# The last of four late tanh rounds in wide form, with three expert tiles inside it, and the first expert tile moved forward

## The diff under test

In the last late round VectorE adds the bias into the ring for up to four pieces, and ScalarE makes their tanh in one instruction of 128 x 2048, in place; the ring is used as three slots of four pieces there (20 groups, of four or three pieces). That round holds the expert tiles 5, 6 and 7 where it held 5 to 8; tile 8 follows it. The second late round holds the first tile's `up` earlier and its `down` inside; VectorE takes the first tile's rows ahead of the routing of the second group. The steps of the last group's softmax and routing stand one expert tile earlier in every program.

```diff
--- before.py
+++ after.py
@@ -327,6 +327,7 @@
         feat_done = sem("feat_done")
 
         h_ready = sem("h_ready")
+        sums_ready = sem("sums_ready")
         h_used = sem("h_used")
         rho_ready = sem("rho_ready")
         rho_out = sem("rho_out")
@@ -376,8 +377,12 @@
         ORDER = [(r, c, j) for r in range(TR) for c in range(DC) for j in range(4) if 4 * r + j < TI]
         ROUND = len(ORDER)
         HALF = R // 2
-        EARLY = 9
-        ROUND_AT = [0, 4, 8]
+        ROUND_AT = [0, 4, 7]
+        WIDE = [(k, c, r, len([j for rr, cc, j in ORDER if (rr, cc) == (r, c)])) for k, r, c in
+                ((i, r, c) for i, (r, c, j) in enumerate(ORDER) if j == 0)]
+
+        def wide_slot(q):
+            return 4 * (q % 3)
 
 
         FUSED = [(4, 1, 0, 0, 0, 0), (5, 1, 0, 1, 0, 1), (6, 2, 0, 2, 1, 1), (8, 4, 1, 0, 1, 1), (12, 1, 2, 0, 1, 1),
@@ -680,8 +685,14 @@
                     col = txt_bias[:, c, tt:tt + 1] if isinstance(tt, int) else txt_bias[:, c, bass.ds(tt, 1)]
                     nc.scalar.activation(ring[:, k % RING, :], feat_t[:, u, c, :], ACT.Tanh, bias=col).then_inc(h_ready, 1)
 
+            def wide_rows(q0, q1):
+                for q in range(q0, q1):
+                    act.wait_ge(sums_ready, q + 1)
+                    h = ring[:, wide_slot(q):wide_slot(q) + WIDE[q][3], :]
+                    nc.scalar.activation(h, h, ACT.Tanh).then_inc(h_ready, WIDE[q][3])
+
             def front_plain(i):
-                j, l = i + 1, i + 2
+                j, l, m = i + 1, i + 2, i + 3
                 ffn_up_silu(i)
                 ffn_exp(i)
                 att_exp(l, 0)
@@ -779,25 +790,31 @@
             attend_exp(1)
             tanh_rows(L, 1, 10, 24)
             attend_gates(1)
-            tanh_rows(L, 1, 24, 52)
+            tanh_rows(L, 1, 24, 54)
             picks_exp_of(1)
-            tanh_rows(L, 1, 52, 68)
+            tanh_rows(L, 1, 54, 60)
             gelu(0)
-            tanh_rows(L, 1, 68, ROUND)
-            for it in range(2, IT):
-                tanh_rows(L, it, 0, 14)
-                for k in range(4):
-                    gelu(4 * it - 7 + k)
-                    tanh_rows(L, it, 18 * k + 14, min(18 * k + 32, ROUND))
+            tanh_rows(L, 1, 60, ROUND)
+            tanh_rows(L, 2, 0, 14)
+            for k in range(4):
+                gelu(k + 1)
+                tanh_rows(L, 2, 18 * k + 14, min(18 * k + 32, ROUND))
+            wide_rows(0, 4)
+            gelu(5)
+            wide_rows(4, 10)
+            gelu(6)
+            wide_rows(10, 16)
+            gelu(7)
+            wide_rows(16, len(WIDE))
+            gelu(8)
             gelu(9)
+            attend_exp(2)
             gelu(10)
-            attend_exp(2)
+            attend_gates(2)
             gelu(11)
-            attend_gates(2)
             gelu(12)
-            gelu(13)
             picks_exp_of(2)
-            for m in range(14, MOE_TILES):
+            for m in range(13, MOE_TILES):
                 gelu(m)
 
         @block.vector
@@ -1510,6 +1527,19 @@
                 dve.wait_ge(y_added, m + 1)
                 nc.vector.tensor_scalar(row_out[par], row_out[par], row_gate[:, slot], None, ALU.mult).then_inc(y_ready, 1)
 
+            def wide_sums(q0, q1):
+                n0 = (UNITS * IT - 1) * ROUND
+                for q in range(q0, q1):
+                    k, c, r, n = WIDE[q]
+                    if q < 3:
+                        dve.wait_ge(h_used, n0 + 4 * q + 4)
+                    else:
+                        dve.wait_ge(h_used, n0 + RING + WIDE[q - 3][0] + WIDE[q - 3][3])
+                    for j in range(n):
+                        tt = (IT - 1) * TI + (L * NTU // NTB * M + 4 * r + j)
+                        v = nc.vector.tensor_scalar(ring[:, wide_slot(q) + j, :], feat_t[:, L, c, :], txt_bias[:, c, tt:tt + 1], None, ALU.add)
+                    v.then_inc(sums_ready, 1)
+
             L = UNITS - 1
             attend_scores(0)
             attend_dots(0)
@@ -1526,44 +1556,60 @@
             post(1)
             post_rows(1)
             post_rows_t(1)
-            route_picks(1)
-            route_gates(1)
-            route_places(1)
             dve.wait_ge(bias_y_in, 16)
             dve.wait_ge(tiles_ready, 1)
             take_rows(0)
+            route_picks(1)
+            route_gates(1)
             take_rows(1)
+            route_places(1)
             lay_tiles(1)
             take_rows(2)
+            take_y(0)
             rho_round(L, 1)
-            take_y(0)
-            for m in range(1, EARLY):
+            for m in range(1, 4):
                 take_rows(m + 2)
-                if m == 4:
-                    rho_round(L, 2)
-                if m == 8:
-                    rho_round(L, 3)
                 take_y(m)
+            take_rows(6)
+            wide_sums(0, 2)
+            rho_round(L, 2)
+            wide_sums(2, 3)
+            take_y(4)
+            wide_sums(3, 5)
+            take_rows(7)
+            wide_sums(5, 8)
+            take_y(5)
+            wide_sums(8, 11)
+            take_rows(8)
+            wide_sums(11, 14)
+            take_y(6)
+            wide_sums(14, 17)
+            take_rows(9)
+            wide_sums(17, len(WIDE))
+            rho_round(L, 3)
+            take_y(7)
+            take_rows(10)
+            take_y(8)
+            attend_scores(2)
             take_rows(11)
+            attend_dots(2)
             take_y(9)
-            attend_scores(2)
             take_rows(12)
-            attend_dots(2)
+            post(2)
             take_y(10)
             take_rows(13)
-            post(2)
+            post_rows(2)
+            post_rows_t(2)
             take_y(11)
             take_rows(14)
-            post_rows(2)
-            post_rows_t(2)
-            take_y(12)
-            take_rows(15)
             route_picks(2)
             route_gates(2)
             route_places(2)
+            take_y(12)
+            take_rows(15)
+            lay_tiles(2)
             take_y(13)
             take_rows(16)
-            lay_tiles(2)
             take_y(14)
             take_y(15)
             take_y(16)
@@ -1744,6 +1790,7 @@
 
             def tanh_rows(u, it, k0, k1):
 
+                wide = isinstance(u, int) and isinstance(it, int) and u * IT + it == UNITS * IT - 1
                 n0 = (it + u * IT) * ROUND
                 for k in range(k0, k1, 4):
                     m = min(4, ROUND - k)
@@ -1753,7 +1800,11 @@
                     for kk in range(k, k + m):
                         r, c, j = ORDER[kk]
                         last = c == DC - 1 and 4 * (r + 1) + j >= TI
-                        v = mm(pr[32 * j:32 * j + 32, :], window[:, c, 31 - r:63 - r], ring[:, kk % RING, :],
+                        slot = kk % RING
+                        if wide:
+                            q = WIDE.index(next(w for w in WIDE if w[0] <= kk < w[0] + w[3]))
+                            slot = wide_slot(q) + kk - WIDE[q][0]
+                        v = mm(pr[32 * j:32 * j + 32, :], window[:, c, 31 - r:63 - r], ring[:, slot, :],
                                start=r == 0 and c == 0, stop=last)
                     v.then_inc(h_used, m)
 
@@ -1991,41 +2042,53 @@
             rho_turn(1)
             tanh_rows(L, 1, 4, 36)
             rows4_turn(1)
-            tanh_rows(L, 1, 36, 44)
+            tanh_rows(L, 1, 36, 40)
+            turn_rows(0)
+            tanh_rows(L, 1, 40, 44)
             router(1)
-            tanh_rows(L, 1, 44, 52)
-            ranks(1)
-            tanh_rows(L, 1, 52, 60)
+            tanh_rows(L, 1, 44, 48)
             pe.wait_ge(experts_in, 16 * E)
-            turn_rows(0)
             up(0)
             turn_rows(1)
-            tanh_rows(L, 1, 60, ROUND)
+            tanh_rows(L, 1, 48, 56)
+            ranks(1)
+            tanh_rows(L, 1, 56, 64)
             up_next(0)
+            tanh_rows(L, 1, 64, 72)
             down(0)
-            for it in range(2, IT):
-                for k in range(4):
-                    m = 4 * it - 7 + k
-                    a = 20 * k
-                    tanh_rows(L, it, a, a + 8)
-                    up_next(m)
-                    tanh_rows(L, it, a + 8, min(a + 16, ROUND))
-                    if k == 3:
-                        tanh_rows(L, it, a + 16, ROUND)
-                    down(m)
-                    if k < 3:
-                        tanh_rows(L, it, a + 16, a + 20)
+            tanh_rows(L, 1, 72, ROUND)
+            for k in range(4):
+                m = k + 1
+                a = 20 * k
+                tanh_rows(L, 2, a, a + 8)
+                up_next(m)
+                tanh_rows(L, 2, a + 8, min(a + 16, ROUND))
+                if k == 3:
+                    tanh_rows(L, 2, a + 16, ROUND)
+                down(m)
+                if k < 3:
+                    tanh_rows(L, 2, a + 16, a + 20)
+            for k in range(3):
+                m = k + 5
+                a = 24 * k
```

(27 more changed lines are left out.)

## The program it belongs to

```python
# second cross attention: features are the layer-normed rows
txt_proj = einsum('btd,de->bte', textual_features, Ws)
feat_proj = einsum('bfd,de->bfe', features, W)
h = tanh(txt_proj[:, None, :, :] + feat_proj[:, :, None, :] + b)   # 2 x 1024 rows x 154 texts x 256
rho = einsum('bftd,d->bft', h, w[:, 0])
...
# mixture of experts
router_probs = softmax(x_flat @ router_w.T)
top_k_probs, top_k_idx = top_k(router_probs, 2)
top_k_probs = top_k_probs / (top_k_probs.sum(axis=-1, keepdims=True) + 1e-08)
cw = (one_hot(top_k_idx, E) * top_k_probs[..., None]).sum(axis=1)
for e in range(8):
    h = new_gelu(x_flat @ w1[e].T + b1[e])          # 256 -> 1024
    output = output + cw[:, e:e + 1] * (h @ w2[e].T + b2[e])
```

## Where the time went without the edit

| what | us |
|---|---|
| time before, median of three runs | 1466.34 |
| the profiled execution, its own time | 1465.36 |
| its span in the profile | 1463.6 |
| TensorE busy | 1221.3 (83%) |
| ScalarE busy | 1033.4 (71%) |
| VectorE busy | 988.1 (68%) |
| GpSimd busy | 204.2 (14%) |

### One profiled run, no edit

One profiled execution on the slowest core, in us unless ns is written; L12 is line 12 of the kernel. 1 busy time (PEld: TensorE's weight loads), 2 busy tenths in 40 slices (PEclk: granted clock), 3 DMA queues, 4 the chain that ended last, 5 costly groups with the idle time before them and its releaser, 6 DMA issues.

```text
span 1463.6 us, 25616 instructions
## 1 busy us (share of the span) xinstructions
PE 1221.3 (83%) x8562; PEld 768.9 (53%) x8562; DVE 988.1 (68%) x2395; ACT 1033.4 (71%) x1750; POOL 204.2 (14%) x202
## 2 busy tenths in 40 slices
PE   5577777799888888988879888876679899899997
PEld 2356555454544445545445443331235567789996
DVE  3579998879999979999997998856541104511111
ACT  0223432499999979999979999999899996223331
POOL 1010111101011010110101102100330101322222
PEclk9578988799999989999998999887779999999998
DMA  6970000000000000000000000007223334466662
GB/s 211 347 219 1 0 0 0 0 1 4 1 4 3 0 12 1 2 2 0 2 6 7 3 1 3 3 1 298 101 74 122 97 105 124 146 186 177 177 181 66
DMA packets 49508, 98.41 MB, mean 67 GB/s; under 512 B 6920, under 2 KB 39304, under 8 KB 42760
## 3 DMA queue, kind: packets, MB, share of 16 engines
q1 hardware_dynamic: 40680, 88.17, 17.8%
q0 software_dynamic: 7152, 8.53, 3.4%
q10 hardware_dynamic: 1584, 0.53, 0.2%
HBM read 67.74 MB, written 30.28 MB: 67 GB/s over the span
## 4 chain that ended last, share of the span: by engine, by line
PE 34%; DVE 30%; ACT 22%; issue 9%; POOL 2%; DMA 1%; ACTq 1%; DVEq 0%; SPq 0%; POOLq 0%
ACT arena L681 18%; PE pa L1954 8%; PE pf L1974 7%; PE pr L1756 5%; PE pf L1701 2%; DVE arena L1120 2%; DVE arena L1133 2%; DVE arena L1078 2%; PE pf L1742 2%; DVE arena L942 2%; PE pf L1719 2%; DVE arena L1109 2%; PE pa L1645 1%; DVE arena L1082 1%; DVE arena L1135 1%
## 5 line engine op out<-in xcount | busy, mean ns | idle before, releaser
L681 ACT ACTIVATE arena<-arena 128x512 f32<-128x512 f32 x1248 | 775.8, 716 | 47.3 <-PE pr L1756 24.4
L1756 PE MATMUL pr<-arena 128*32 128x512 f32 x2496 | 354.0, 655 | 68.9 <-ACT arena L681 64.5
L1756 PEld LDWEIGHTS pr<-arena 128*32 128x32 f32 x2496 | 64.1, 113 | 245.0 <-ACT arena L681 170.2
L765 ACT ACTIVATE arena<-pa,arena 128x128 f32<-128x128 f32 x312 | 87.8, 377 | 137.2 <-PE pa L1954 136.7
L1954 PE MATMUL pa<-arena 128*128 128x128 f32 x1248 | 151.3, 280 | 12.6 <-ACT arena L765 8.8
L1954 PEld LDWEIGHTS pa<-arena 128*128 128x128 f32 x1248 | 148.8, 197 | 22.7 <-issue 16.7
L1974 PE MATMUL pf<-arena 128*128 x624 | 144.0, 383 | 0.7 <-issue 0.7
L1974 PEld LDWEIGHTS pf<-arena 128*128 128x128 f32 x624 | 116.4, 191 | 23.3 <-issue 7.7
L1495 DVE TENSOR_SCALAR arena<-arena 128x1 int32<-128x1 f32 x39 | 6.0, 154 | 149.4 <-PE pf L1941 149.4
L1509 DVE TENSOR_TENSOR arena<-pf,arena 128x256 f32<-128x256 f32 x39 | 16.6, 425 | 125.4 <-PE pf L1974 118.6
L587 POOL DMA_INDIRECT out<-arena x39 | 60.8, 1558 | 278.3 <-DVE arena L1511 263.2
(11 more groups left out here) (276 smaller groups left out, 1827.1 us busy)
## 6 DMA issues: line engine op xcount, KB each, us to landing
arena<-in_w SPq DMA_DIRECT2D x47, 1024.0 KB, 13.2
rows_d<-arena SPq DMA_DIRECT2D x1, 17028.0 KB, 60.9
arena<-rows_d SPq DMA_DIRECT2D x39, 132.0 KB
arena<-in_x SPq DMA_DIRECT2D x2, 1024.0 KB, 12.4
rho_d<-arena SPq DMA_DIRECT2D x64, 20.0 KB
arena<-rho_d SPq DMA_DIRECT2D x4, 320.0 KB, 3.4
arena<-in_mask SPq DMA_DIRECT2D x2, 616.0 KB, 9.8
arena<-in_w_up_t SPq DMA_DIRECT2D x1, 1024.0 KB, 9.8
```

Source lines behind the costliest of these rows:

```text
L681: nc.scalar.activation(ring[:, k % RING, :], feat_t[:, u, c, :], ACT.Tanh, bias=col).then_inc(h_ready, 1)
L765: v = nc.scalar.activation(hid_t[m % 2][:, n], hid_acc[:, n], ACT.Gelu_apprx_tanh, bias=bias_up[:, bass.ds(e * FC + f, 1)])
L1756: v = mm(pr[32 * j:32 * j + 32, :], window[:, c, 31 - r:63 - r], ring[:, kk % RING, :], start=r == 0 and c == 0, stop=last)
```

## Forecast, written ahead of the run

The prediction took ScalarE to bound the last late round and TensorE the kernel after it. Its terms, -10 for the round, +7 for the tile, -5 and -2, summed to -10: 1456.5 us, range 1448 to 1468.

## On the chip

The kernel now needs 0.93% more time.

The change makes the kernel slower: 1480.13 us (1478.66 to 1482.08, four runs) beside 1465.89 us before (1465.07 to 1468.89), a ratio of 1.0093 with a 95% interval of 1.008 to 1.0106. The forecast was 1456.5 us, in a range of 1448 to 1468. The profiled execution after took 1478.66 us, its span is 1476.9 us: 13.3 more than before.

What follows compares the result with a forecast made beforehand.

Steps and rivals of the forecast that it cites:

- The step that failed: Last late round: ScalarE and VectorE each need about 46 us, TensorE under 52, so about 49 us, minus 10.
- The sum for ScalarE: Last late round: 20 wide tanh groups cost at most 38 us, one gelu of some 3 us leaves, about 46 us.
- the row that the addition was scaled from: VectorE, last late round: 0.354 us on 128x256, scaled to 0.5 us at 512 columns, 39 us for 78 bias additions.
- a ring in which the engines take turns around `up`: Last late round: three slots force turns around up and down, round keeps 60 us, about 1472 us; slower had chance 0.10.
- plus 7.2 for the tile that goes behind the round: Tail after the last late round: tile 8 moves there and adds one tile of TensorE time, 7.2 us.
- minus 5 in the tail, because the routing stands one tile earlier: Before tile 17: the scatter hides behind one more tile; with the wait for the ranks some 5 us go.
- minus 2 from the earlier first tile: The earlier first tile was to spare ScalarE about 2 us.
- -10: Last late round: shortened by 10 us, to about 49 us.

## Review

### Why the prediction was wrong

The main cause of the slowdown: in ScalarE's program of the last late round (the round whose tanh went into the wide form, with sums by VectorE and three slots of four pieces) each gelu of an expert tile stands two groups of tanh behind the point where TensorE needs it for its next `up`, the product that makes the next tile's hidden values. TensorE waits 4.1, 4.6 and 4.6 us for it, ScalarE then finds all three slots full and waits 5.8 to 6.4 us, and the round takes 65.68 us where it took 58.14. With only the three gelu moved two groups earlier the round took 46.50 us and the kernel 1462.17 us, 18 us below the change and 0.3% below the kernel before. The second part of the loss is the expert tile that went behind the round, about 7 us; with the round in step the tile is more than paid for (the round is 11.6 us shorter than before).

Point by point:

- The step that failed: three engines with about 46 us of work each in the round were expected to finish it in about 49. The work itself was hardly larger than that: TensorE was busy 48.80 us (42.27 with gelu in step), ScalarE 42.49, VectorE 33.32 (an addition of 512 columns lasts 0.481 us where 0.5 was estimated, and they overlap, so that 78 are busy for 31.9 us). The sum for ScalarE gives 44.5 (57.46 less 10 and 3) and not 46, and a tile's gelu measured 2.16 us and not 3; the row that the addition was scaled from is a multiplication by a column. None of this is what failed: with gelu in step the round took 46.50 us. What was wrong is that the round's length was taken from the fullest engine, without laying the three programs beside each other. The prediction named a ring in which the engines take turns around `up`, as the strongest way to a slower kernel, with 1472 us, and gave slower a chance of 0.10; that ring is what happened, and it cost more than that, as the round did not keep its length but grew by 7.5 us. The reason could be read from the programs: TensorE's `up` at pieces 8, 32, 56, gelu at 16, 40, 64.
- That it is the order and not the count of slots was shown from both sides. A fourth slot alone left the kernel at 1479.97 us. With the narrow form put back in that round (ScalarE adds the bias itself, one tanh a piece, 13 slots) and gelu as late as in the change the round still took 63.42 us, with gelu in step 55.21.
- The Trainium skill (PSUM — Partial Sum Buffer, Engine vs sequencer instructions) says that the queues of ScalarE, VectorE and GpSimd are strict FIFO. The trace agrees: with a fourth slot free, VectorE's sums still stood behind its step for the next tile's rows (`take_rows`), which waited up to 8.2 us for TensorE, and once one group of sums was put ahead of it the kernel went from 1479.97 to 1470.67 us.
- The step "plus 7.2 for the tile that goes behind the round" held: the way from the end of the round to the first `up` of the last stage (tile 17) grew from 72.55 to 79.62 us.
- The step "minus 5 in the tail, because the routing stands one tile earlier" did not: only 1.6 us came, from tile 17 on, and that is its first `up` alone, which took 3.84 us at a granted clock of 1.00 where it took 5.47 at 0.68; TensorE's wait ahead of it was 1.59 us where it was 2.17. It is no steady gain, as with gelu moved two groups earlier the same wait was 5.55 us and the `up` took 5.83. The wait for the ranks is 2.79 us as before; there too VectorE takes a tile's rows ahead of the routing. And the scatter of rows is not what tile 17 waits for directly. The additions into the output of tiles 12 to 14 queue behind it on GpSimd, each waiting for the one before to land, so VectorE waits 2.90 us for a store and TensorE 1.59 us behind it. After the change (timeline):

```profile
1272.39 0.64 PE L1984 MATMUL pa<-arena 128*128 128x32 f32 x2 [2.79 <-DVE arena L1429]
...
1287.12 1.60 POOL L592 DMA_INDIRECT out<-arena  x1 [0.30 <-issue]
...
1294.22 1.57 POOL L592 DMA_INDIRECT out<-arena  x1 [5.50 <-DMA out<-arena]
...
1299.91 1.55 POOL L592 DMA_INDIRECT out<-arena  x1 [4.12 <-DMA out<-arena]
...
1305.21 0.42 DVE L1526 TENSOR_TENSOR arena<-pf,arena 128x256 f32<-128x256 f32 x1 [2.90 <-DMA out<-arena]
...
1306.61 3.84 PE L2005 MATMUL pa<-arena 128*128 128x128 f32 x32 [1.59 <-DVE arena L1515]
```

- The step "minus 2 from the earlier first tile" came and went: the second late round took 60.25 us where it took 62.62, but the third took 56.29 where it took 53.82 (its end at 1161.31 against 1161.01). About half of that is the wide form of the round behind it: with the narrow form put back the third round took 55.09 us, as the copy that ends it no longer stands behind two groups of sums. The other 1.3 us were there in that run too; the first `up` of the third round waits 2.82 us for gelu where it waited 1.19, and takes 5.44 us where it took 3.81. Which part of the change causes that was not run.

Expected -10, -5 and -2 with +7 for the tile; in the spans +7.5, -1.6, +0.3 and +7.1, which is +13.3. Not tried: VectorE's order alone with three slots, the wide form with four tiles in the round, and another order of GpSimd's additions and scatter. How much of the longer `up` products is the clock alone was not separated from the waits, as both went together with the gelu in step.

### What to carry to other kernels

Before trusting a round's length to its fullest engine, write the programs of all engines side by side in one unit (here pieces) and see, at every point where one engine needs another's result, how many pieces stand ahead of it there and how many slots are then left; a lag of two groups in a ring of three leaves one. When an engine gets shorter work, the places of the other work in its program have to be counted anew. And a chain freed of one wait should be checked for the next one behind it, here the queue of additions on GpSimd.

### What the runs showed of the hardware

- TensorE's granted clock went down with its waits: in the round with three waits of 4 to 5 us ahead of `up` it was 0.82, between its two levels (1.2 and 2.4 GHz), and an `up` took 5.4 to 6.0 us; without the waits it was 0.96 and an `up` took 3.8. Around the second wait it was 1.00 in the 3.75 us of work before it, 0.64 in the `up` behind it and 1.00 again in the 6.5 us of work after that. So a wait cost more than its own length.
- Narrow tanh overlap: each lasts 0.72 us, but a run of 28 takes 17.24 us, 0.62 us each, so four cost 2.5 us. A tanh of 2048 columns lasts 1.91 us, and three in a row take 5.51, 1.84 each. The wide form saves 25% and not the third that the durations suggest. The Trainium skill (ScalarE: Activation LUTs, Rules for kernel authors) gives about 0.3 us for an activation and 0.83 ns for each element; an estimate by that page is 0.72 us for a narrow tanh, with its bias, of 512 columns. The trace agrees (0.716 us); the overlap makes the real cost of one in a row less.
